# Filling the pipeline of a two-layer graph network: the first graph's V ahead of its Q, and five moved pieces of work

## The chip, the cores and the metric

The kernel runs on one core of one Trainium2 chip. The metric is the device time of one execution in microseconds; lower is better. The five engines of the core are TensorE (PE in the profile; its weight loads have a queue of their own, PEld), VectorE (DVE), ScalarE (ACT), GpSimd (POOL) and SyncE (SP), which issues the transfers. Each engine takes its instructions strictly in the order in which the program lists them, and waits on semaphores where it needs another engine's result.

## The reference

For each of 32 graphs there are 256 nodes with 256 features (`x`) and a weighted adjacency matrix (`adj`). Cut to what matters:

```
h = relu(layernorm(x))
agg = (adj @ h) / max(sum(adj, axis=-1), 1e-6)
x = x + relu(concat([h, agg]) @ W.T)                      # layer 0
h = relu(layernorm(x))
H = (adj != 0);  w = adj[:, 0, :]
Dn = 1 / (H @ w);  Be = 1 / sum(H, axis=nodes)            # 0 where not > 0
conv(h, W, b) = Dn * (H @ (Be * (H.T @ (h @ W.T)))) + b
g = layernorm(relu(conv(h, W1, b1)), gamma, beta)
x = x + h + conv(g, W2, b2)                               # layer 1
```

## The kernel before

All matmuls are made exact to float32 by splitting each operand into a high and a low half (`_hi`, `_lo`) and adding three products: hi·hi, hi·lo, lo·hi. A high half is a ScalarE copy, a low half a subtraction on VectorE or GpSimd. So nearly every tile goes TensorE, ScalarE, VectorE (or GpSimd), TensorE.

Per graph the stages are: `stats_1`, `aggr_1`, `rstd_1` (mean and reciprocal deviation of a row), `centre_xT`, `hT_high`, `hT_low` (the normalised features, transposed), `QV` (h times both halves of `W` at once, 512 columns: Q in the first 256, V in the last), `V_high`, `Q_copy`, `V_low`, `R` (adj times V, with the degree in an added column), `degrees`, `aggregate`, `residual` (which gives x1), `stats_2`, `aggr_2`, `norm2`, `h_2`, `h2_high`, `h2_low`, `A` (H, Be and H.T multiplied together), `uT` (A times h2), `hidden` (uT times W1), `conv1`, `relu_g`, `g_transposed`, `gT_high`, `gT_low`, `q_raw` (times W2) and `y_out`.

The 32 graphs are a software pipeline written out by hand: a round of TensorE's order is `uT(b)`, `R(b+1)`, `A(b+1, 0)`, `hidden(b)`, `A(b+1, 1)`, `y_out(b-1)`, `g_transposed(b, 0)` and `(b, 1)`, `QV(b+2)`, `q_raw(b)`. The function `fill` of each engine lists what stands ahead of the loop: the loading and splitting of the weights and the first stages of graphs 0 to 2 (`g0`, `g1`, `g2`; `g3` is loaded). The change touches the fills alone, apart from the waits named below. All transfers are issued by SyncE, whose order does not change.

In the fill before, TensorE runs `warm_up` transposes, `QV(g0)`, `mean_row(g1)`, `R(g0)`, `A(g0)`, `w2_sums` (four float32 products for the mean of W2), `QV(g1)`, `mean_row(g2)`, `cb_sum` (four float32 products, beta times W2), `uT(g0)`, and then a first round without `uT`. ScalarE copies Q behind V for each half, and `V_low` waits for the semaphore of the Q copy. VectorE has `centre_xT(g1)`, `stats_1(g2)`, `hT_low(g1)` and `aggr_1(g2)` ahead of `degrees(g0)`. GpSimd has all of `w1_low` (the low half of W1) ahead of `norm2(g0)`, and `w2_low` ahead of `y_part(g0)`. PSUM is eight banks, given out by hand (`ps_*`).

Of the kernel before, what the change touches and what calls it, by code (L numbers as in the profile page):

```python
# [48 lines left out]
def gnn_two_layers_kernel(nc, x, xT, adjT, WabT, W1T, b1, gamma, beta, W2T, b2, out):  # L49
# [25 lines left out]
    with ExitStack() as ctx:  # L75
# [77 lines left out]
        ps_mean, ps_cb = bank[6][:, 0:F], bank[7][:, 0:F]  # L153
# [19 lines left out]
        def ps_y(g):  # L173

            if not isinstance(g.round, int) or g.off < B - 3:
# [13 lines left out]
                 "wab_hi_ready wab_ready w1_hi_ready w1_ready w2_scaled w2_sums_ready w2_centred cb_summed cb_ready w2_mean_ready w2g_ready stats3_ready mv3_ready ve_last_ready rstd_last_ready y_last_ready y_last_done w2_hi_ready w2_ready "  # L189
# [10 lines left out]
         wab_hi_ready, wab_ready, w1_hi_ready, w1_ready, w2_scaled, w2_sums_ready, w2_centred, cb_summed, cb_ready, w2_mean_ready, w2g_ready, stats3_ready, mv3_ready, ve_last_ready, rstd_last_ready, y_last_ready, y_last_done, w2_hi_ready, w2_ready,  # L200
# [106 lines left out]
        def _(pool):  # L307
# [15 lines left out]
            def w1_low():  # L323
                pool.wait_ge(w1_hi_ready, 1)
                for k in range(NC):
                    for o in range(2):
                        cols = slice(o * F, (o + 1) * F)
                        i = pool.tensor_tensor(W1_lo[:, k, cols], W1T_raw[:, k, cols], W1_hi[:, k, cols].bitcast(F32),
                                               ALU.subtract)
                i.then_inc(w1_ready, 1)  # L330
# [98 lines left out]
            def fill():  # L429
                constants()  # L430
                rstd_1(g0)
                adj_low(g0)
                rstd_1(g1)
                gamma_mean()
                B_low_first()
                w_low(g0)
                w1_low()
                norm2(g0)
                adj_low(g1)
                rstd_1(g2)  # L440
# [40 lines left out]
        def _(act):  # L481
# [124 lines left out]
            def round_from_adj(b):  # L606
                first, ahead = b.plus(1), b.plus(2)
                if ahead.exists:
                    adj_high(ahead)
                if b.exists:  # L610
                    for c in range(NC):
                        relu_g(b, c)
                if b.exists:
                    gT_high(b, 0)
                if first.exists:
                    A_high(first, 1)
                if b.exists:
                    gT_high(b, 1)
                    mean_3(b)
                if first.exists:  # L620
                    h_2(first)
                if ahead.exists:
                    V_high(ahead, 0)
                    Q_copy(ahead, 0)
                if first.exists:
                    h2_high(first)
                if ahead.exists:
                    Be_high(ahead)
                    V_high(ahead, 1)
                    Q_copy(ahead, 1)  # L630
                if b.exists:
                    squares_3(b)
                if ahead.exists:
                    B_high(ahead)

            def fill():
                hT_high(g0)
                wab_high(0)
                wab_high(1)
                adj_high(g0)  # L640
                V_high(g0, 0)
# [17 lines left out]
                cb_copy()  # L659
# [35 lines left out]
        def _(dve):  # L695
# [9 lines left out]
            def V_low(g, c):  # L705
# [3 lines left out]
                                         op0=ALU.mult, op1=ALU.subtract).then_inc(V_lo_ready, 1)  # L709

# [213 lines left out]
            def fill():  # L924
                stats_1(g0)
                aggr_1(g0)
                centre_xT(g0)
                hT_low(g0)
                wab_low(0)
                wab_low(1)  # L930
                stats_1(g1)
                aggr_1(g1)
                H_T(g0)
                count_1(g0)
                B_e(g0)
# [14 lines left out]
                aggr_2(g0)  # L950
                A_low(g0, 0)
                A_low(g0, 1)
                stats_1(g3)
# [40 lines left out]
                V_low(g2, 1)  # L994

# [71 lines left out]
        def _(pe):  # L1067
# [14 lines left out]
            def w2_sums():  # L1082
                pe.wait_ge(w2_scaled, 1)
                product(ps_mean, [(gamma_n[:, o:o + 1].to_broadcast([P, P]), W2T_raw[:, o, :])
                                  for o in range(HC)]).then_inc(w2_sums_ready, 1)

            def cb_sum():
                pe.wait_ge(A_lo_ready, g0.count(NC))
# [48 lines left out]
            def hidden(g):  # L1137
                pe.wait_ge(uT_lo_ready, g.count(1))
                if not g.plus(-1).exists:
                    pe.wait_ge(w1_ready, 1)  # L1140
# [42 lines left out]
            def QV(g):  # L1183
                pe.wait_ge(hT_lo_ready, g.count(1))
                if not g.plus(-1).exists:
                    pe.wait_ge(wab_ready, NC)
                if g.plus(-1).exists and not (isinstance(g.round, int) and g.off == 1):
# [20 lines left out]
            def round_from_R(b):  # L1208
# [23 lines left out]
            def fill():  # L1232
# [4 lines left out]
                QV(g0)  # L1237
# [7 lines left out]
                cb_sum()  # L1245
# [59 lines left out]
```

## Time and profile before

| | us |
|---|---|
| median of three runs (492.75 to 492.89) | 492.81 |
| the profiled execution, its own time | 492.43 |
| its span in the profile | 490.3 |
| TensorE busy in the span | 479.9 (98%) |
| VectorE, ScalarE, GpSimd busy | 424.6, 382.4, 322.1 |

Times of the trace are microseconds from the start of the span. In a timeline, a row has the start, the duration, the engine, the line, the operation, what it writes and reads, and the count; in brackets stands the idle time of its engine before it, with who ended it. Instructions of one engine overlap a little, and a matmul's duration includes a tail in which the next already runs, so that pace is read from one start to the next.

### The profile page before, as it was taken

The page shows a single profiled execution, that of the slowest core. Times are in us where ns is not written, and L with a number is a line of the kernel's source. Part 1 is how long each engine was busy: PE and PEld are TensorE (multiplying, and loading weights), DVE is VectorE, ACT ScalarE, POOL GpSimd, SP SyncE. Part 2 cuts the span into 40 slices and gives each one's busy share as a digit, 9 for nine tenths or more (in the row PEclk, how much of TensorE's full clock was granted, in tenths as well). Part 3 has the DMA queues.
Part 4 walks back from the last instruction along what each step waited for, and adds up shares of the span by engine and source line. Part 5 has one row for each costly group of instructions (what it writes and reads, how often), then busy time and mean ns, then how long its engine had stood idle before and what let it go on. Part 6 is the DMA issues. An engine that isn't in the chain of part 4 may idle for free.

```text
span 490.3 us, 10961 instructions
## 1 busy us (share of the span) xinstructions
PE 479.9 (98%) x3256; PEld 442.8 (90%) x3256; DVE 424.6 (87%) x1327; ACT 382.4 (78%) x992; POOL 322.1 (66%) x505
## 2 busy tenths in 40 slices
PE   7899999999999999999999999999999999999986
PEld 7788989999999999999999999999999999999975
DVE  5888888998888898888898888899888889888875
ACT  3867887877888877888877788787788787788762
POOL 3686766667766667766666876666776666776533
PEclk9999999999999999999999999999999999999999
DMA  8534543344543344553334554334454334540001
GB/s 274 156 34 76 97 93 83 48 92 75 96 93 91 63 63 75 96 95 91 71 54 79 92 96 92 76 50 91 76 96 93 91 58 70 78 75 23 23 23 43
DMA packets 48725, 39.75 MB, mean 81 GB/s; under 512 B 10816, under 2 KB 48064, under 8 KB 48704
## 3 DMA queue, kind: packets, MB, share of 16 engines
q1 hardware_dynamic: 48704, 39.50, 42.4%
q8 instruction: 10, 0.16, 0.1%
q14 instruction: 11, 0.09, 0.1%
HBM read 27.27 MB, written 8.39 MB: 73 GB/s over the span
## 4 chain that ended last, share of the span: by engine, by line
PE 90%; DVE 4%; ACT 2%; issue 1%; DMA 1%; POOL 1%; SPq 0%; DVEq 0%; POOLq 0%; ACTq 0%
PE bank L1071 79%; PE bank L1168 5%; PE bank L1134 3%; PE bank L1128 3%; DMA WabT_raw<-WabT 1%; DVE g L718 1%; DVE x L803 0%; ACT g L541 0%; DVE stats L810 0%; ACT h L557 0%; DVE hT_lo L738 0%; DVE Wab_lo L698 0%; POOL rstd L361 0%; DVE gT_lo L703 0%; POOL h_lo L372 0%
## 5 line engine op out<-in xcount | busy, mean ns | idle before, releaser
L372 POOL TENSOR_TENSOR h_lo<-h,h_hi 128x512 fp32r<-128x512 f32 x29 | 37.6, 1296 | 71.0 <-ACT h_hi L563 71.0
L1071 PE MATMUL bank<-W_hi,gT_hi 128*128 128x256 f32 x256 | 72.4, 283 | 1.0 <-DVE gT_lo L703 1.0
L1071 PE MATMUL bank<-W_lo,gT_hi 128*128 128x256 f32 x256 | 72.4, 283 | 0.0
L1071 PE MATMUL bank<-W_hi,gT_lo 128*128 128x256 f32 x256 | 72.4, 283 | 0.0
L541 ACT ACTIVATE g<-g 128x512 f32<-128x512 f32 x64 | 40.5, 632 | 22.5 <-DVE g L718 22.0
L525 ACT ACTIVATE gT_hi<-bank 128x512 fp32r<-128x512 f32 x64 | 38.4, 601 | 24.0 <-PE bank L1168 24.0
L1071 PE MATMUL bank<-Wab_hi,hT_hi 128*128 128x512 f32 x128 | 53.3, 416 | 0.5 <-DVE Wab_lo L698 0.5
L703 DVE TENSOR_TENSOR uT_lo<-bank,uT_hi 128x512 fp32r<-128x512 f32 x32 | 22.1, 692 | 36.0 <-ACT uT_hi L529 36.0
L718 DVE SCALAR_TENSOR_TENSOR g<-bank,Dn,b_bc 128x512 f32<-128x512 f32 x64 | 48.0, 750 | 6.0 <-PE bank L1071 3.7
L1071 PEld LDWEIGHTS bank<-W_hi,gT_hi 128*128 128x128 f32 x256 | 49.0, 191 | 2.8 <-issue 1.4
L557 ACT ACTIVATE h<-x,nmr,rstd 128x256 f32<-128x256 f32 x64 | 35.0, 594 | 21.1 <-POOL nmr L363 21.1
L1071 PE MATMUL bank<-Wab_lo,hT_hi 128*128 128x512 f32 x128 | 50.5, 395 | 0.0
L1071 PE MATMUL bank<-W_hi,uT_hi 128*128 128x512 f32 x128 | 50.4, 394 | 0.0
L1071 PE MATMUL bank<-Wab_hi,hT_lo 128*128 128x512 f32 x128 | 50.4, 394 | 0.0
L1071 PE MATMUL bank<-W_hi,uT_lo 128*128 128x512 f32 x128 | 50.3, 393 | 0.0
L1071 PEld LDWEIGHTS bank<-W_lo,gT_hi 128*128 128x128 f32 x256 | 49.0, 191 | 1.3
L1071 PE MATMUL bank<-W_lo,uT_hi 128*128 128x512 f32 x128 | 49.8, 389 | 0.0
L1071 PEld LDWEIGHTS bank<-W_hi,gT_lo 128*128 128x128 f32 x256 | 49.0, 191 | 0.0
L533 ACT ACTIVATE q_hi<-q 128x256 fp32r<-128x256 f32 x64 | 26.8, 418 | 25.0 <-DVE q L713 20.6
L353 POOL TENSOR_TENSOR q_lo<-q,q_hi 128x256 fp32r<-128x256 f32 x62 | 44.8, 744 | 1.6 <-ACT q_hi L533 1.6
L568 ACT ACTIVATE squares<-g,nmean 128x512 f32<-128x512 f32 x62 | 44.3, 724 | 0.0
L703 DVE TENSOR_TENSOR gT_lo<-bank,gT_hi 128x512 fp32r<-128x512 f32 x64 | 43.6, 681 | 0.8 <-ACT gT_hi L525 0.7
(132 smaller groups left out, 1756.0 us busy)
## 6 DMA issues: line engine op xcount, KB each, us to landing
x_s<-x SPq DMA_DIRECT2D x32, 256.0 KB, 2.9
xT_s<-xT SPq DMA_DIRECT2D x32, 256.0 KB, 3.1
adjT_s<-adjT SPq DMA_DIRECT2D x32, 256.0 KB, 2.7
out<-y SPq DMA_DIRECT2D x31, 256.0 KB, 2.2
mean_bc<-mean_row SPq DMA_DIRECT2D x29, 128.0 KB, 6.3
WabT_raw<-WabT SPq DMA_DIRECT2D x2, 256.0 KB, 5.2
W2T_raw<-W2T SPq DMA_DIRECT2D x1, 512.0 KB, 5.7
W1T_raw<-W1T SPq DMA_DIRECT2D x1, 512.0 KB, 6.9
```

The lines of the kernel that those rows point to most:

```text
L353: pool.tensor_tensor(q_lo[:, c, :], q[:, c, :], q_hi[:, c, :].bitcast(F32), ALU.subtract).then_inc(q_lo_ready, 1)
L372: pool.tensor_tensor(h2_lo[:, :, :], h2[:, :, :], h2_hi[:, :, :].bitcast(F32), ALU.subtract).then_inc(h2_lo_ready, 1)
L525: act.activation(gT_hi[:, c, :, :], ps_gT[c], ACT.Copy).then_inc(gT_hi_ready, 1)
L533: act.activation(q_hi[:, c, :], q[:, c, :], ACT.Copy).then_inc(q_hi_ready, 1)
L541: act.activation(g[:, c, :], g[:, c, :], ACT.Relu, accum_out=gsum[:, c:c + 1]).then_inc(g_ready, 1)
L557: i = act.activation(h2[:, c, :], x1[:, c, :], ACT.Relu, scale=rstd2[:, c:c + 1], bias=nmr2[:, c:c + 1])
L568: i = act.activation(squares[:, c, :], g[:, c, :], ACT.Square, scale=HID ** -0.5, bias=nmean3[:, c:c + 1], accum_out=var3[:, c:c + 1])
L703: dve.tensor_tensor(out_, whole, hi.bitcast(F32), ALU.subtract).then_inc(lo_ready, 1)
L718: dve.scalar_tensor_tensor(out=g[:, c, :], in0=ps_w1(g_)[c][:, :], scalar=Dn[g_.slot4][:, c:c + 1], in1=b1_bc[:, :], op0=ALU.mult, op1=ALU ...
L1071: i = pe.matmul(out_[:, 0:rhs.shape[-1]], lhsT, rhs, start=n == 0, stop=n == len(pairs) - 1)
L1128: pe.matmul(ps_A[c][:, 0:N + 2], HT[:, e, part(c)], B_hi[:, e, :], start=e == 0, stop=False)
L1168: i = pe.transpose(ps_gT[c][:, o, :], g[:, c, part(o)], ident[:, :])
```

## The change

1. The first graph's `QV` becomes `QV_first`: 24 products of 256 columns in place of 12 of 512, V's halves of both node chunks first (into banks 2 and 3), then Q's (banks 5 and 6). For V it waits for each half of Wab by itself.
2. ScalarE copies V's two halves first, then Q's; `V_low_first` waits for V's copy and no longer for Q's.
3. `wab_high(0)` stands ahead of `hT_high(g0)` on ScalarE, and `wab_low(0)` ahead of `hT_low(g0)` on VectorE.
4. On VectorE `hT_low(g1)`, `stats_1(g2)` and `aggr_1(g2)` move behind `aggr_2(g0)`; V's low halves stand ahead of `B_e`, and `H_T(g0)` ahead of `aggr_1(g1)`.
5. On GpSimd `w1_low` is cut in two, with `norm2(g0)` between the halves; `gamma_mean` stands behind `w_low(g0)`, `y_part(g0)` ahead of `w2_low`.
6. `cb_sum` moves from ahead of `uT(g0)` to between the two `g_transposed(g0)`, into bank 5; its copy moves behind `gT_high(g0, 1)`. `hidden(g1)` waits for that copy instead of `A(g1, 1)`.

```diff
-        ps_mean, ps_cb = bank[6][:, 0:F], bank[7][:, 0:F]
+        ps_mean, ps_cb = bank[6][:, 0:F], bank[5][:, 0:F]
+        ps_V_first, ps_Q_first = [bank[2], bank[3]], [bank[5], bank[6]]
...
@@ GpSimd, fill @@
                 rstd_1(g1)
-                gamma_mean()
                 B_low_first()
                 w_low(g0)
-                w1_low()
+                gamma_mean()
+                w1_low(0)
                 norm2(g0)
+                w1_low(1)
                 adj_low(g1)
...
                 x1_b2(g0)
+                y_part(g0)
                 w2_low()
-                y_part(g0)
...
@@ ScalarE @@
+            def V_high_first(c):
+                act.wait_ge(rstd1_ready, 1)
+                act.wait_ge(V_first_ready, c + 1)
+                act.activation(V_hi[:, c, 0:F], ps_V_first[c][:, 0:F], ACT.Copy,
+                               scale=rstd1[0][:, c:c + 1]).then_inc(V_first_hi_ready, 1)
...
                     gT_high(b, 1)
+                    if not b.plus(-1).exists:
+                        cb_copy()
                     mean_3(b)
...
             def fill():
+                wab_high(0)
                 hT_high(g0)
-                wab_high(0)
                 wab_high(1)
                 adj_high(g0)
-                V_high(g0, 0)
-                Q_copy(g0, 0)
-                V_high(g0, 1)
-                Q_copy(g0, 1)
+                V_high_first(0)
+                V_high_first(1)
+                Q_copy_first(0)
+                Q_copy_first(1)
...
@@ VectorE, fill @@
                 centre_xT(g0)
+                wab_low(0)
                 hT_low(g0)
-                wab_low(0)
                 wab_low(1)
                 stats_1(g1)
+                H_T(g0)
                 aggr_1(g1)
-                H_T(g0)
+                V_low_first(0)
                 count_1(g0)
+                V_low_first(1)
                 B_e(g0)
                 Be_high(g0)
                 Be_low(g0)
-                V_low(g0, 0)
-                V_low(g0, 1)
                 centre_xT(g1)
-                stats_1(g2)
-                hT_low(g1)
-                aggr_1(g2)
                 degrees(g0)
                 deg_rec(g0)
+                dve.wait_ge(QV_copied, g0.count(NC))
                 aggregate(g0)
                 residual(g0)
                 stats_2(g0)
                 dve.wait_ge(stats2_ready, 1)
                 aggr_2(g0)
+                hT_low(g1)
+                stats_1(g2)
+                aggr_1(g2)
...
@@ TensorE @@
             def A(g, c):
-                elif isinstance(g.round, int) and g.off == 1:
-                    pe.wait_ge(cb_ready, 1)
...
+            def QV_first():
+                pe.wait_ge(hT_lo_ready, 1)
+                hi, lo = hT_hi[0], hT_lo[0]
+                for half, ps in ((slice(F, 2 * F), ps_V_first), (slice(0, F), ps_Q_first)):
+                    for f in range(NC):
+                        if half.start == F:
+                            pe.wait_ge(wab_ready, f + 1)
+                        for c in range(NC):
+                            pe.matmul(ps[c][:, 0:F], hi[:, f, part(c)], Wab_hi[:, f, half], start=f == 0, stop=False)
+                            pe.matmul(ps[c][:, 0:F], hi[:, f, part(c)], Wab_lo[:, f, half], start=False, stop=False)
+                            i = pe.matmul(ps[c][:, 0:F], lo[:, f, part(c)], Wab_hi[:, f, half], start=False,
+                                          stop=f == NC - 1)
+                            if f == NC - 1:
+                                i.then_inc(V_first_ready if half.start == F else QV_ready, 1)
...
                         g_transposed(b, c)
+                        if c == 0 and not done.exists:
+                            cb_sum()
...
                 warm_up(22)
-                QV(g0)
+                QV_first()
                 mean_row(g1)
                 R(g0)
                 A(g0, 0)
...
                 mean_row(g2)
-                cb_sum()
                 uT(g0)
```

VectorE, graph 0's aggregation in the fill, before (`bank1` and `bank2` are R's two halves; `hT_lo1`, `x_s2` and `mv1_0` belong to graphs 1, 2 and 2):

```order
L760 TENSOR_TENSOR zT<-xT_s1,bank0 128x512
L772 BN_STATS stats1<-x_s2 128x6 x2
L738 SCALAR_TENSOR_TENSOR hT_lo1<-zT,hT_hi1 128x512
L778 BN_AGGR mv1_0<-stats1 128x2 x2
L784 TENSOR_SCALAR deg<-bank1 128x1
L784 TENSOR_SCALAR deg<-bank2 128x1
L789 RECIPROCAL rdeg<-deg 128x2
```

With the change, from `stats2` of graph 0 on:

```order
L829 BN_STATS stats2<-x1 128x6 x2
L834 BN_AGGR mv2<-stats2 128x2 x2
L757 SCALAR_TENSOR_TENSOR hT_lo1<-zT,hT_hi1 128x512
L791 BN_STATS stats1<-x_s2 128x6 x2
L797 BN_AGGR mv1_0<-stats1 128x2 x2
L742 TENSOR_SCALAR D<-bank4 128x1
L743 TENSOR_TENSOR A_lo0<-bank4,A_hi0 128x256
```

Three pieces of work have gone from in front of the degrees to behind `mv2`, and so stand in front of everything that VectorE does up to `h2_lo`.

GpSimd, around graph 0's second normalisation (`ve2` to `nmr2`) with the change:

```order
L393 TENSOR_TENSOR B_lo<-adjT_s0,B_hi 128x2
L334 TENSOR_TENSOR gamma_n<-gamma_s,per_hidden 128x4
L328 TENSOR_TENSOR W1_lo<-W1T_raw,W1_hi 128x256 x2
L358 TENSOR_TENSOR ve2<-mv2,eps_ln 128x2
L359 TENSOR_TENSOR nm2<-mv2,neg_one 128x2
L361 TENSOR_TENSOR rstd2<-ve2,neg_half 128x2
L363 TENSOR_TENSOR nmr2<-nm2,rstd2 128x2
L328 TENSOR_TENSOR W1_lo<-W1T_raw,W1_hi 128x256 x2
L367 TENSOR_TENSOR adj_lo<-adjT_s1,adj_hi 128x512
```

Before, all four `W1_lo` stood ahead of `ve2` and `adj_lo` came straight behind `nmr2`; two of the four now stand between them.

## Rows read from the trace of the kernel before

**Rows 1.** Windows: us, busy us and count of PE, PEld, DVE, ACT, POOL; granted clock, DMA share, GB/s.

```profile
12.30:13.60 1.30, 0.01 (x1) 0.00 (x0) 0.54 (x2) 1.30 (x5) 0.72 (x1) 1.00 1.09 370
...
72.00:490.00 418.00, 412.76 (x2835) 382.46 (x2833) 366.38 (x1137) 330.03 (x864) 274.61 (x420) 1.00 0.41 74
```

**Rows 2.** Chain that ended last, in order of time, 14 to 23 us: start, us, what.

```profile
14.92 0.69 DVE hT_lo L738
...
15.91 0.18 DVE rdeg L789
...
18.61 0.04 DVE mv L815
...
18.93 0.20 POOL ve L358
...
22.14 0.70 DVE h_lo L703
```

**Rows 3.** Timeline of PE, 9 to 42 us.

```profile
9.06 0.47 PE L1071 MATMUL bank<-Wab_hi,hT_hi 128*128 128x512 f32 x1 [0.50 <-DVE Wab_lo L698]
...
13.60 0.39 PE L1071 MATMUL bank<-V_hi,adj_hi 128*128 128x258 f32 x1 [1.29 <-DVE V_lo L707]
...
20.85 1.89 PE L1071 MATMUL bank<-W2T_raw,beta_s 128*128 128x256 f32 x8
22.89 0.39 PE L1071 MATMUL bank<-A_hi,h_hi 128*128 128x256 f32 x1
...
29.60 0.66 PE L1168 MATMUL bank<-ident,g 128*128 128x128 f32 x4
30.99 0.66 PE L1168 MATMUL bank<-ident,g 128*128 128x128 f32 x4 [0.73 <-ACT g L541]
...
37.04 0.28 PE L1071 MATMUL bank<-W_hi,gT_lo 128*128 128x256 f32 x1
37.40 0.38 PE L1071 MATMUL bank<-A_hi,h_hi 128*128 128x256 f32 x1
...
40.36 0.40 PE L1128 MATMUL bank<-B_hi,HT 128*128 128x258 f32 x2
40.60 0.72 PE L1134 MATMUL bank<-B_lo,HT 128*128 128x258 f32 x2
41.16 0.39 PE L1071 MATMUL bank<-W_hi,uT_hi 128*128 128x512 f32 x1
```

**Rows 4.** Groups by line, shapes apart, 0 to 41 us: busy us, mean ns.

```profile
L1071 PE MATMUL bank<-W2T_raw,beta_s 128*128 128x256 f32 x8 | 1.9, 379 | 0.0
```

**Rows 5.** Timeline of ACT, 6 to 9 us.

```profile
6.85 1.34 ACT L484 ACTIVATE Wab_hi<-WabT_raw 128x512 fp32r<-128x512 f32 x2
```

**Rows 6.** Timeline of DVE, 13 to 39 us.

```profile
13.06 0.48 DVE L707 SCALAR_TENSOR_TENSOR V_lo<-bank,rstd,V_hi 128x256 fp32r<-128x256 f32 x1 [0.91 <-ACT Q L516]
...
19.54 0.74 DVE L772 BATCH_NORM_STATS2 stats<-x_s 128x6 f32<-128x256 f32 x2
...
20.48 0.39 DVE L823 TENSOR_SCALAR_CACHE_REDUCE HT<-adjT_s 128x256 fp32r<-128x256 f32 x1
...
21.25 0.33 DVE L829 TENSOR_SCALAR cnt<-cnt 128x2 f32<-128x2 f32 x1
...
21.61 0.17 DVE L833 RECIPROCAL Be<-cnt 128x2 f32<-128x2 f32 x1
...
38.42 0.70 DVE L763 TENSOR_TENSOR bank<-xT_s,mean_bc 128x512 f32<-128x512 f32 x1
```

**Rows 7.** Timeline of POOL, 15 to 39 us.

```profile
15.84 2.81 POOL L328 TENSOR_TENSOR W_lo<-W1T_raw,W_hi 128x256 fp32r<-128x256 f32 x4 [1.64 <-ACT W_hi L488]
...
20.28 1.28 POOL L367 TENSOR_TENSOR adj_lo<-adjT_s,adj_hi 128x512 fp32r<-128x512 f32 x1
...
21.79 0.69 POOL L383 TENSOR_TENSOR rstd<-ve,neg_half 128x2 f32<-128x2 f32 x1
...
38.78 0.39 POOL L387 TENSOR_TENSOR ve<-var,eps_ln 128x2 f32<-128x2 f32 x1 [2.49 <-ACT squares L568]
```

More of the change, by code:

```diff
@@ L188, in gnn_two_layers_kernel @@
         names = ("const_zeroed const_ready "
-                 "wab_hi_ready wab_ready w1_hi_ready w1_ready w2_scaled w2_sums_ready w2_centred cb_summed cb_ready w2_mean_ready w2g_ready stats3_ready mv3_ready ve_last_ready rstd_last_ready y_last_ready y_last_done w2_hi_ready w2_ready "
+                 "wab_hi_ready wab_ready w1_hi_ready w1_ready w2_scaled w2_sums_ready w2_centred cb_summed cb_ready w2_mean_ready w2g_ready stats3_ready mv3_ready ve_last_ready rstd_last_ready V_first_ready V_first_hi_ready y_last_ready y_last_done w2_hi_ready w2_ready "
                  "mean1_ready QV_ready R_ready A_ready uT_ready w1out_ready gT_ready q_ready y_ready "
@@ L199, in gnn_two_layers_kernel @@
         (const_zeroed, const_ready,
-         wab_hi_ready, wab_ready, w1_hi_ready, w1_ready, w2_scaled, w2_sums_ready, w2_centred, cb_summed, cb_ready, w2_mean_ready, w2g_ready, stats3_ready, mv3_ready, ve_last_ready, rstd_last_ready, y_last_ready, y_last_done, w2_hi_ready, w2_ready,
+         wab_hi_ready, wab_ready, w1_hi_ready, w1_ready, w2_scaled, w2_sums_ready, w2_centred, cb_summed, cb_ready, w2_mean_ready, w2g_ready, stats3_ready, mv3_ready, ve_last_ready, rstd_last_ready, V_first_ready, V_first_hi_ready, y_last_ready, y_last_done, w2_hi_ready, w2_ready,
          mean1_ready, QV_ready, R_ready, A_ready, uT_ready, w1out_ready, gT_ready, q_ready, y_ready,
@@ L321, in constants, with w1_low @@
                 pool.wait_ge(const_ready, 1)
-            def w1_low():
+            def w1_low(k):
                 pool.wait_ge(w1_hi_ready, 1)
[L325 to L329, printed above, removed]
+                for o in range(2):
+                    cols = slice(o * F, (o + 1) * F)
+                    i = pool.tensor_tensor(W1_lo[:, k, cols], W1T_raw[:, k, cols], W1_hi[:, k, cols].bitcast(F32),
+                                           ALU.subtract)
                 i.then_inc(w1_ready, 1)
@@ L517, in Q_copy, with Q_copy_first @@
                                scale=rstd1[g.slot][:, c:c + 1]).then_inc(QV_copied, 1)
+            def V_high_first(c):
[3 more added lines that the diff above has]
+                               scale=rstd1[0][:, c:c + 1]).then_inc(V_first_hi_ready, 1)
+            def Q_copy_first(c):
+                act.wait_ge(QV_ready, c + 1)
+                act.activation(Q1[:, c, :], ps_Q_first[c][:, 0:F], ACT.Copy,
+                               scale=rstd1[0][:, c:c + 1]).then_inc(QV_copied, 1)
             def A_high(g, c):
@@ L658, in fill @@
                 Q_copy(g1, 1)
-                cb_copy()
                 B_high(g1)
@@ L709, in V_low, with V_low_first @@
                                          op0=ALU.mult, op1=ALU.subtract).then_inc(V_lo_ready, 1)
+            def V_low_first(c):
+                dve.wait_ge(V_first_hi_ready, c + 1)
+                dve.scalar_tensor_tensor(out=V_lo[:, c, :], in0=ps_V_first[c][:, 0:F], scalar=rstd1[0][:, c:c + 1],
+                                         in1=V_hi[:, c, 0:F].bitcast(F32), op0=ALU.mult,
+                                         op1=ALU.subtract).then_inc(V_lo_ready, 1)
             def final_q(g, c):
@@ L950, in fill @@
                 aggr_2(g0)
+                hT_low(g1)
+                stats_1(g2)
+                aggr_1(g2)
                 A_low(g0, 0)
                 A_low(g0, 1)
+                dve.wait_ge(mv1_ready, g2.count(1))
                 stats_1(g3)
@@ L994, in fill @@
                 V_low(g2, 1)
+                dve.wait_ge(cb_ready, 1)
             def stats_3(c):
@@ L1083, in w2_sums @@
                 pe.wait_ge(w2_scaled, 1)
+                pe.wait_ge(QV_copied, g0.count(NC))
                 product(ps_mean, [(gamma_n[:, o:o + 1].to_broadcast([P, P]), W2T_raw[:, o, :])
@@ L1087, in cb_sum @@
             def cb_sum():
-                pe.wait_ge(A_lo_ready, g0.count(NC))
                 product(ps_cb, [(beta_s[:, o:o + 1].to_broadcast([P, P]), W2T_raw[:, o, :])
@@ L1139, in hidden @@
                 if not g.plus(-1).exists:
-                    pe.wait_ge(w1_ready, 1)
+                    pe.wait_ge(w1_ready, NC)
+                elif isinstance(g.round, int) and g.off == 1:
+                    pe.wait_ge(cb_ready, 1)
                 for c in range(NC):
@@ L1184, in QV @@
                 pe.wait_ge(hT_lo_ready, g.count(1))
-                if not g.plus(-1).exists:
-                    pe.wait_ge(wab_ready, NC)
-                if g.plus(-1).exists and not (isinstance(g.round, int) and g.off == 1):
+                if isinstance(g.round, int) and g.off == 1:
+                    pe.wait_ge(QV_copied, g0.count(NC))
+                else:
                     pe.wait_ge(x1_ready, g.plus(-1).count(1))
```

## Prediction

> **What bounds the kernel now.** I read the windows first. From 72 us on TensorE is busy 412.76 of 418 us [rows 1]; so whatever the change brings is settled in the fill, and the end moves by as much as TensorE does once its pauses in the fill are over. The timeline of TensorE shows these pauses. It starts on the first QV at 9.06, rests 1.29 ahead of R(g0) at 13.60, ends `cb_sum` (start 20.85) and waits a little for uT(g0) at 22.89, rests between the two g transposes at 29.60 and 30.99, once more ahead of uT(g1) at 37.40, and in the B_lo products, whose pair at 40.60 lasts 0.72 where the pair before it lasts 0.40 [rows 3]. With `hidden(g1)` at 41.16 the pauses of the fill end. So the question is: **how much earlier than 41.16 does `hidden(g1)` start?**
>
> The chain of waits tells why uT(g0) is as late as 22.89. It goes through VectorE's hT_lo(g1) at 14.92, which stands ahead of the degrees though R needs none of it, then rdeg 15.91, aggr_2 18.61, GpSimd's norm2 from 18.93, ScalarE's h2, and h2_lo at 22.14 [rows 2].
>
> **The start.** Wab lands at 6.85, and ScalarE's copy of a 512-column tile takes some 0.63 [rows 5]. hT_hi now stands behind the first copy: it ends at about 8.0, hT_lo on VectorE (0.69, [rows 2]) at 8.8, and TensorE, 0.15 later, starts at 8.95 instead of 9.06. The 24 products of 256 columns replace 12 of twice the width; 256 columns take 0.12 from start to start (0.24 for a pair, from 40.36 to 40.60 [rows 3]), so 2.9 in all, as before. Gain 0.1.
>
> **R.** V is complete after 12 products, 1.44, and a tail: 10.65. Two V copies end by 11.25, VectorE (busy with H_T until about 11.0) makes both V_lo of 0.48 [rows 6] by 12.0. TensorE itself comes out of Q's products and `mean_row` at 12.15. R starts there instead of at 13.60 [rows 3]: 1.45 sooner.
>
> **VectorE from R to h2_lo.** R's twelve products (1.44), their tail and the degree put rdeg at 13.95, where it was 15.91 [rows 2]: 1.96 sooner. From rdeg to aggr_2 it took 2.70 [rows 2]: aggr_2 at 16.65. Now the three moved pieces come: hT_lo(g1), 0.6 of a step, and stats_1 with aggr_1 of graph 2, which for graph 3 took from 19.54 to 20.48 [rows 6], 0.94. From aggr_2 to H_T(g1) it was 1.87 (18.61 [rows 2] to 20.48 [rows 6]); so H_T starts at 16.65 + 1.87 + 1.54 = 20.06, and `count_1` 0.77 later (20.48 to 21.25 [rows 6]) at 20.83. Of the 1.96, only 0.4 is left.
>
> **What GpSimd does to that.** In the trace `count_1` took 0.33 and ended at 21.58, just behind GpSimd's adj_lo (20.28 + 1.28 = 21.56) [rows 6, 7]. And GpSimd's ve took 0.39 from 38.78, ending just behind VectorE's zT (38.42 + 0.70) [rows 6, 7]. Either engine can hold up the other. So I place adj_lo(g1): mv2 releases norm2 0.32 behind aggr_2 (18.61 to 18.93 [rows 2]), at 16.97; hT_lo(g1), which runs on VectorE until 17.5, holds its first operation until 17.55, some 0.38 more than its own time. What follows norm2 started 1.35 behind it (18.93 [rows 2] to 20.28 [rows 7]): that is now the second half of W1_lo, at 18.70. Four such pieces took 2.81 [rows 7], two 1.40; adj_lo runs from 20.10 to 21.38 and holds `count_1` to 21.40. Then h2_lo can start, as before, 0.20 behind the end of `count_1` (21.61 + 0.17 against 21.58 [rows 6]): **21.60**. h2_hi is long there: 3.53 behind aggr_2 before [rows 2], so about 20.6 even with the hold-up. uT(g0) follows h2_lo by 0.75 (22.14 [rows 2] to 22.89 [rows 3]): **22.35, a gain of 0.54**.
>
> The two bounds: unhindered, `count_1` (0.16 shorter) leads to h2_lo at 21.2 and uT(g0) at 21.95; and nothing is gained at uT(g0) if VectorE is later by 0.5 somewhere. I take 22.35, as the two hold-ups stand in rows.
>
> One more hold-up is possible. GpSimd's next work is `rstd_1(g2)`, whose power of 0.69 [rows 7] now comes at about 21.6. If it held h2_lo as adj_lo held `count_1`, h2_lo would start at 22.3, uT(g0) at 23.05. Before, the power ran from 21.79 to 22.48 [rows 7], h2_lo started at 22.14 and still took 0.70 [rows 2]; so the sum goes without it. The Trainium skill ("SBUF — State Buffer", "Who interferes with whom") speaks against the change there: a VectorE instruction with two inputs in SBUF and a GpSimd instruction that reads SBUF share a port, and the later one waits out the earlier; by that rule the hold-up would come, and 0.7 more with it.
>
> **cb_sum.** Its eight records last 1.89 with the last one's tail [rows 3]; with 0.379 each [rows 4] they step by 0.216, so it costs 1.73. Before, it stood in front of uT(g0), which h2_lo released anyway: taking it away there gives nothing more. Now it stands between the transposes. From uT(g0) to the first it is 6.71 (22.89 to 29.60 [rows 3]), without a pause: 29.06. The first takes 0.49, cb_sum 1.73: the second starts at 31.28, where it was 30.99. The pause of some 0.9 is filled and 0.8 is lost. So by then the change is **0.29 behind**. Everything that released the second transpose before (conv1, relu_g) comes 0.5 sooner and no longer matters.
>
> **What the first round gives back.** From there to the last q_raw nothing waited: 37.04 [rows 3] becomes 37.28 (the second transpose saves 0.05 by not waiting), and uT(g1) can follow at 37.40, the time it had before. But before it had a first step of 0.22 for a wait on h2_lo; now h2_lo(g1) is there, since y_part no longer waits for w2_low's four pieces and norm2(g1) starts when mv2 is there: 0.1. The B_lo pair waited 0.32 (0.72 less 0.40 [rows 3]) as ScalarE was late with uT_hi; its queue is about 0.6 sooner, TensorE not, so this pause goes. `hidden(g1)` starts at 37.40 + 28 products of 0.12 = 40.75 instead of 41.16: **0.4 gained**.
>
> Nothing else is seen to cost: all transfers keep their order and SyncE's queue; w1_low's second half is done by 20.1 and needed only by `hidden(g0)`, behind uT, R and A; QV(g1) waits for hT_lo(g1) until 17.6, a new pause that is hidden behind VectorE's way to h2_lo (without that cover all of it, some 1.3, would be lost); cb's copy stands on ScalarE in front of h_2(g1), which waits for norm2 anyway, and `hidden(g1)` asks for it only at 40.75.
>
> **The sum.** The profiled execution took 492.43, 0.38 under the median of the runs. 492.81 − 0.4 = **492.4 us**. 0.2% is 1 us, and about what a measurement of this kernel can tell from no change; I forecast no change that counts.
>
> **Rivals.**
> - *The whole of R's lead comes through.* If VectorE reached h2_lo as soon as h2_hi is there (its moved pieces behind each other's waits), h2_lo would start 3.53 behind aggr_2, at 20.2, uT(g0) at 20.95, 1.4 sooner than in the forecast: 491.0. For it: the chain did run through ScalarE before [rows 2]. Against: the count of VectorE's steps, 4.95 from aggr_2 to h2_lo where the chain needs 3.53.
> - *The moved pieces eat everything.* VectorE is later by 0.5, or GpSimd's power holds h2_lo: uT(g0) at 22.9 to 23.05, cb_sum's 0.8 lost, the first round's 0.7 given back, 492.9 to 493.1. The change would then not do what it says. For it: two hold-ups of this kind stand in the rows. Against: h2_lo's own 0.70 [rows 2].
> - *Slower: the clock.* R, A and w2_sums end at about 16.3 (1.44, eight products of 0.12, and 1.73, behind 12.15), so TensorE pauses twice within 6 us, 1.3 (to 17.6) and 1.6 (20.7 to 22.35), with QV(g1) between. Through the single pause of 1.3 before, the granted clock stood at 1.00 [rows 1], its 2.4 GHz level. If it fell to 1.2 GHz behind the second pause, uT(g0) and R(g1), 24 products or 2.9 us, would take twice that: 492.4 + 2.9 = 495.3. It decides from the point where the granted clock in the windows behind 22 us reads below 1.00. The Trainium skill ("TensorE: Matmul & The Clock Gate", "Part 1: The HAM clock gate") says that an idle TensorE is put back to the lower level. Against it: TensorE still works about half of that stretch.
>
> **How the numbers follow.** Forecast with its bounds (492.0 to 492.8): 0.70. The whole lead (491.0): 0.12. All eaten (492.9 to 493.1): 0.12. Clock (495.3): 0.06. The range must take in the forecast's bounds and the third case, and half way to 491.0: 491.4 to 493.3 leaves out the clock and most of the second case. Faster by over 0.2% (under 491.8): 0.12; slower by over 0.2% (over 493.8): 0.06; within: 0.82.
>
> **What would show it.** Right: R(g0) at about 12.15, rdeg near 13.95, `count_1` of g1 long and ending with adj_lo near 21.4, uT(g0) near 22.35, no pause around the eight beta products between the transposes, uT(g1) near 37.4, B_lo's pair at 0.40, `hidden(g1)` near 40.75. Wrong: uT(g0) before 21.7 or after 22.9; a pause left in the first round; a granted clock under 1.00; or pauses of TensorE that are new behind 41 us.

## The result and the profile after

The changed kernel takes **491.32 us** (14 runs, 490.68 to 491.90) where the kernel before took 492.82 beside it: a ratio of 0.9967, interval 0.9960 to 0.9974. It is faster by 1.5 us, 0.33%; 492.4 was forecast, and "faster by over 0.2%" had 0.12. The profiled execution took 491.11, its span is 489.0.

The first products and the pauses of TensorE stand in its timeline (the answers to [rows 3]):

```profile
8.27 0.39 PE L1224 MATMUL bank<-Wab_hi,hT_hi 128*128 128x256 f32 x1 [0.31 <-DVE hT_lo L757]
...
11.53 0.39 PE L1093 MATMUL bank<-V_hi,adj_hi 128*128 128x258 f32 x1
...
17.11 0.50 PE L1093 MATMUL bank<-Wab_hi,hT_hi 128*128 128x512 f32 x1 [1.06 <-DVE hT_lo L757]
...
21.80 0.39 PE L1093 MATMUL bank<-A_hi,h_hi 128*128 128x256 f32 x1 [1.41 <-DVE h_lo L716]
...
28.51 0.66 PE L1190 MATMUL bank<-ident,g 128*128 128x128 f32 x4
29.01 1.89 PE L1093 MATMUL bank<-W2T_raw,beta_s 128*128 128x256 f32 x8
30.74 0.60 PE L1190 MATMUL bank<-ident,g 128*128 128x128 f32 x4
...
39.93 0.40 PE L1154 MATMUL bank<-B_lo,HT 128*128 128x258 f32 x2
40.17 0.39 PE L1093 MATMUL bank<-W_hi,uT_hi 128*128 128x512 f32 x1
```

QV starts at 8.27 (forecast 8.95), R(g0) at 11.53 (12.15), uT(g0) at 21.80 (22.35), `hidden(g1)` at 40.17 (40.75). All are some 0.6 earlier than forecast, and so is what comes first: Wab's landing. The chain of waits of the changed kernel (start, us, what) has it in its third line here, from 1.77 to 6.23; ScalarE's copy starts on it, 0.59 sooner than in [rows 5]:

```profile
1.26 0.45 SPq L239
1.72 0.05 issue
1.77 4.47 DMA WabT_raw<-WabT
6.23 0.02 issue
6.26 0.64 ACT Wab_hi L485
```

The hold-ups between VectorE and GpSimd came where they were placed. VectorE's and GpSimd's timelines (the answers to [rows 6, 7]):

```profile
16.40 0.66 DVE L757 SCALAR_TENSOR_TENSOR hT_lo<-zT,hT_hi 128x512 fp32r<-128x512 f32 x1
...
20.41 0.55 DVE L848 TENSOR_SCALAR cnt<-cnt 128x2 f32<-128x2 f32 x1
...
21.08 0.67 DVE L716 TENSOR_TENSOR h_lo<-h,h_hi 128x512 fp32r<-128x512 f32 x1
```

```profile
16.57 0.55 POOL L358 TENSOR_TENSOR ve<-mv,eps_ln 128x2 f32<-128x2 f32 x1 [0.57 <-DVE mv L834]
...
19.65 1.29 POOL L367 TENSOR_TENSOR adj_lo<-adjT_s,adj_hi 128x512 fp32r<-128x512 f32 x1
...
21.16 1.13 POOL L383 TENSOR_TENSOR rstd<-ve,neg_half 128x2 f32<-128x2 f32 x1
```

norm2's first operation waits out hT_lo(g1) (0.55, to 17.12, where hT_lo(g1) ends at 17.06), `count_1` ends just behind adj_lo (20.96 against 20.94), and h2_lo is not held: it is there first, and GpSimd's power waits for it (1.13 instead of 0.69). The granted clock stays at 1.00, its 2.4 GHz level, through both pauses.

What was overlooked lies at 67 us, far behind `hidden(g1)`. TensorE's timeline there, of the kernel before and then of the changed one:

```profile
66.69 0.28 PE L1071 MATMUL bank<-W_lo,gT_hi 128*128 128x256 f32 x1
66.81 0.28 PE L1071 MATMUL bank<-W_hi,gT_lo 128*128 128x256 f32 x1
67.14 0.38 PE L1071 MATMUL bank<-A_hi,h_hi 128*128 128x256 f32 x1
67.36 0.28 PE L1071 MATMUL bank<-A_lo,h_hi 128*128 128x256 f32 x1
```

```profile
65.82 0.28 PE L1093 MATMUL bank<-W_hi,gT_lo 128*128 128x256 f32 x1
65.94 0.28 PE L1093 MATMUL bank<-A_hi,h_hi 128*128 128x256 f32 x1
66.06 0.28 PE L1093 MATMUL bank<-A_lo,h_hi 128*128 128x256 f32 x1
```

The starts step by 0.12; before, uT(g3) came 0.33 behind the product in front of it and its second product 0.22 behind that, 0.31 too much. The five later pauses are small; at 125 us the kernel before, in its second profile, steps by 0.19 behind uT's first product in place of 0.12:

```profile
125.27 0.28 PE L1071 MATMUL bank<-W_hi,gT_lo 128*128 128x256 f32 x1
125.39 0.35 PE L1071 MATMUL bank<-A_hi,h_hi 128*128 128x256 f32 x1
125.58 0.28 PE L1071 MATMUL bank<-A_lo,h_hi 128*128 128x256 f32 x1
```

In busy time hardly anything shows, as the modelled ends of the products overlap the pauses. The chain of waits of the kernel before tells how it comes about:

```profile
55.87 1.40 PE bank L1071 x6
57.27 0.03 issue
57.30 0.02 DVEq L717
57.32 0.40 issue
57.72 0.07 DVE g L718
```

TensorE has released conv1 at 57.27, VectorE's queue (DVEq) is through with conv1's wait, L717, at 57.32, and conv1 starts only 0.40 later, with nothing that the profile shows to wait for. From there it goes through `residual`, norm2 and h2 to uT(g3). The same conv1, the first of the loop's body, starts 0.24 to 0.27 behind VectorE's work in front of it at 116, 174, 233, 291 and 349 us; in the changed kernel it is 0.16 at most. There the first one starts 0.14 behind the aggregation's end (56.24):

```profile
55.37 0.87 DVE L813 SCALAR_TENSOR_TENSOR bank<-bank,rdeg,Q 128x256 f32<-128x256 f32 x2
56.38 0.75 DVE L737 SCALAR_TENSOR_TENSOR g<-bank,Dn,b_bc 128x512 f32<-128x512 f32 x1
```

### The profile page after: what moved, and what is told of

It reads as the page before. It is cut to its first block, busy times and chain, and to the rows that moved or that the text cites. A ratio compares the mean times of both kernels' runs of the same rounds, so it can differ in the third digit from the quotient of the medians.

```text
span 489.0 us, 10988 instructions
## 1 busy us (share of the span) xinstructions
PE 478.6 (98%) x3268; PEld 442.4 (90%) x3268; DVE 425.1 (87%) x1327; ACT 382.5 (78%) x992; POOL 322.8 (66%) x505
## 4 chain that ended last, share of the span: by engine, by line
PE 93%; DVE 4%; DMA 1%; ACT 1%; issue 1%; SPq 0%; DVEq 0%
PE bank L1093 81%; PE bank L1190 5%; PE bank L1154 3%; PE bank L1148 3%; DMA WabT_raw<-WabT 1%; DVE stats L829 0%; DVE x L822 0%; DVE g L737 0%; ACT g L553 0%; DVE stats L791 0%; DVE gT_lo L716 0%; PE bank L1224 0%; DVE hT_lo L757 0%; DVE A_lo L743 0%; DVE q L1028 0%
## 5 line engine op out<-in xcount | busy, mean ns | idle before, releaser
L1093 PE MATMUL bank<-Wab_hi,hT_hi 128*128 128x512 f32 x124 | 51.5, 416 | 1.1 <-DVE hT_lo L757 1.1
L1093 PE MATMUL bank<-Wab_lo,hT_hi 128*128 128x512 f32 x124 | 49.0, 395 | 0.0
L1093 PE MATMUL bank<-Wab_hi,hT_lo 128*128 128x512 f32 x124 | 48.9, 394 | 0.0
```

The source lines that it names most:

```text
L1093: i = pe.matmul(out_[:, 0:rhs.shape[-1]], lhsT, rhs, start=n == 0, stop=n == len(pairs) - 1)
```

## The experiments

Each ratio is to the kernel before, run beside. Of the change's parts, four are undone below; the moves on GpSimd and the separate banks of the first graph's halves were not undone.

**What repeats.** Both kernels once more, unchanged.

> The kernel before once more, to see which of its rows repeat. In its first profile the first half of Wab landed at 6.83 us, and ScalarE was busy with hT_hi until 6.74, so that the landing cost 0.09 at most; TensorE started QV at 9.06 and paused a last time ahead of uT of graph 3 at 67 us. Theory 1 (the start): the landing moves by 0.6 us from one execution to the next by chance, but the start stays at 8.97 to 9.06 wherever Wab lands before 6.74, since ScalarE has hT_hi first. Theory 2 (the pause at 67 us is the kernel's own): it is there again, 0.2 to 0.4 us long, at 66.8 to 67.4. Rival to both: the start moves with the landing one for one (8.4 for a landing at 6.2), the pause at 67 us is missing, and the median is as near to 491.3 as to 492.8. By theories 1 and 2 the ratio is 1.000 (0.999 to 1.001).

> The changed kernel once more. Theory 1: its first product follows Wab's first landing, as ScalarE copies that half first: 8.27 us where it lands at 6.23 (landing + 2.04), 8.95 where it lands at 6.85. Theory 2: no pause of TensorE over 0.15 us behind 41 us, ahead of uT of graph 3 in particular; distance to the kernel before 1.3 to 1.6 us, ratio 0.9967 to 0.9975. Rival (the first measurement met early landings by chance): with a landing at 6.8 the start is 8.95, hidden(g1) 40.75, and the time 492.0, a ratio of 0.9985.

The kernel before: 491.91 us beside 491.89, ratio 1.0001 (0.9992 to 1.0010); conv1's lag and the pause at 66.9 us are there again. Its start moved to 8.82 with an earlier landing, so theory 1's 8.97 was too late, but not by as much as the rival's 8.4. The changed kernel: 490.38, ratio 0.9967 (0.9955 to 0.9980); in this profile Wab landed at 6.99 and TensorE started at 9.03, landing + 2.04 as in the first one, with `hidden(g1)` at 40.72. This execution took 491.57 and the others of the kernel 489.82 to 490.52. So the landing is an accident of each execution; the removed lag is not.

**The order of Wab and hT** (undone):

```diff
             def fill():
-                wab_high(0)
                 hT_high(g0)
+                wab_high(0)
...
-                wab_low(0)
                 hT_low(g0)
+                wab_low(0)
```

> Undoes the order of Wab's first half and hT's, on ScalarE and VectorE, and nothing else. Theory 1: the start was gained not by this order but by the products that need one half of Wab alone. ScalarE does hT_hi from 6.15 to 6.78, Wab_hi from 6.75 or its landing (6.85), VectorE hT_lo to 7.5 and the first Wab_lo to 8.2: first product at 8.2 to 8.3 whether Wab lands at 6.2 or 6.8; the second Wab_lo ends at 8.9, six products (0.7) behind the start, so no pause there over 0.1. Time that of the change within 0.3 us: 491.0 to 491.5, ratio 0.9965 to 0.9975. Rival (this order carries the earlier start): first product at 8.9 to 9.0, all behind it 0.6 to 0.7 later, hidden(g1) at 40.8, 491.9 to 492.1, ratio 0.998 to 0.9985.

490.14 us, ratio 0.9966 (0.9952 to 0.9979): theory 1 holds, the order carries nothing that the time shows. The first product came at 8.59, later than expected, since the warm-up transposes themselves lasted that long; `hidden(g1)` at 40.53.

**cb's sum** ahead of uT(g0) again, with its old bank and copy:

```diff
                 mean_row(g2)
+                cb_sum()
                 uT(g0)
...
-                        if c == 0 and not done.exists:
-                            cb_sum()
```

> Puts cb_sum back in front of uT(g0), with its bank and its copy's place of before; all else is the changed kernel's. Theory 3 (the sum's place is worth little): cb_sum fills TensorE's wait for h2_lo and ends at about 21.9, so uT(g0) starts at 21.8 to 22.0 as now; the second pair of g transposes waits again for the relu, with a pause of 0.8 to 0.9, and starts at 29.9 to 30.1, 0.7 sooner than with the sum between; the lead is lost again by hidden(g1), which waits for uT_hi in ScalarE's queue, at 40.1 to 40.4. Time 491.0 to 491.6, ratio 0.9965 to 0.9977. Rival (the sum's place carries the gain): uT(g0) at 22.5 or later, hidden(g1) behind 40.8, 492.0 or more, ratio over 0.9983.

490.20 us, ratio 0.9966 (0.9952 to 0.9979). uT(g0) at 21.76, second transposes at 29.96 with a pause of 0.79, `hidden(g1)` at 39.96: theory 3. From uT(g0) to `hidden(g1)` it took 18.20, with the sum between the transposes 18.37, so the sum's new place costs 0.17 in the fill, too little for the time to show. With this and the order of Wab undone together:

> Undoes the two parts whose undoing alone cost nothing: hT's high half stands ahead of Wab's again, and cb_sum ahead of uT(g0). What is left of the change is the halves in their own banks, V's first, R's chain first on VectorE and GpSimd, and the waits. Theory (the two undone parts carry nothing): first product at 8.5 to 8.6 for any landing of Wab up to 6.8, hidden(g1) at 39.9 to 40.1, time within 0.4 us of the change or below it, ratio 0.996 to 0.9967. Rival (they stand in for each other, so that undoing both costs what neither cost alone): hidden(g1) at 40.5 or later, ratio over 0.9975.

491.03 beside 492.51, ratio 0.9970 (0.9959 to 0.9982), `hidden(g1)` at 40.02: neither part is worth anything that the time shows. The third place for the sum, behind `w2_sums`:

```diff
                 w2_sums()
+                cb_sum()
                 QV(g1)
```

> Puts cb_sum right behind w2_sums, in bank 0, where TensorE waits over 1 us for hT_lo(g1) anyway; its copy follows the mean's on ScalarE. Theory 7 (the eight products between the transposes cost what they take, minus the pause they fill; in TensorE's first wait they cost nothing at uT(g0)): QV(g1) 0.7 later, uT(g0) as in the change, the second pair of g transposes 0.7 sooner with a pause ahead of it, hidden(g1) 0.1 to 0.4 sooner as it is then held by ScalarE's uT_hi and B_lo; time 0.1 to 0.4 us under the change, ratio 0.996 to 0.9967. Rival (QV(g1) is what uT(g0) or the first round hangs on): uT(g0) 0.3 or more later, ratio over 0.9975.

490.61, ratio 0.9972 (0.9963 to 0.9982), second transposes at 30.44, `hidden(g1)` at 40.43 for a start at 8.92, 0.29 sooner than in the repeated change, 0.11 of it by the start. The time shows no gain.

**V ahead of Q** (undone: Q's half first, in the products and the copies):

```diff
-                for half, ps in ((slice(F, 2 * F), ps_V_first), (slice(0, F), ps_Q_first)):
+                for half, ps in ((slice(0, F), ps_Q_first), (slice(F, 2 * F), ps_V_first)):
```

> Undoes the order of the first graph's halves: Q's products and copies first, then V's; own banks and all else stay. Theory 5 (R's lead is what the fill gains): V is complete 1.44 later, so R starts some 1.3 later, at the first product + 4.5 instead of + 3.26 (13.0 for a start at 8.5), aggr_2 at about 17.7, the three moved VectorE pieces, H_T and count_1 behind it, h2_lo at about 22.3, uT(g0) at 22.8 to 23.1 instead of 21.8 to 22.2, hidden(g1) 0.7 to 1.0 later; time up by 0.7 to 1.0 against the change, ratio 0.9982 to 0.9988. Rival (the lead is eaten on VectorE anyway, and the gain is elsewhere): hidden(g1) within 0.2 of the change's for the same start, ratio 0.9963 to 0.9972.

491.57 beside 492.05, ratio 0.9993 (0.9984 to 1.0002). R(g0) at 13.21, uT(g0) at 23.45, `hidden(g1)` at 41.81: theory 5, and more than it said, about 1.2 us. This part carries what the fill gains; without it `hidden(g1)` is 0.65 later than in the kernel before (41.16), for a landing within 0.05 of that kernel's.

**VectorE's three pieces** ahead of the degrees again:

```diff
                 centre_xT(g1)
+                stats_1(g2)
+                hT_low(g1)
+                aggr_1(g2)
                 degrees(g0)
...
                 aggr_2(g0)
-                hT_low(g1)
-                stats_1(g2)
-                aggr_1(g2)
```

> Undoes the order on VectorE: stats_1(g2), hT_low(g1) and aggr_1(g2) stand ahead of the degrees again; the first graph's V half is still first. Theory 6 (VectorE's sum is the same either way, so this part is worth little): aggr_2 comes 0.6 to 0.9 later, at about 17.0, but the three pieces no longer stand between it and h2_lo; uT(g0) at 21.7 to 22.2 for a start at 8.3, time within 0.2 us of the change, ratio 0.9963 to 0.9972. Rival (this part carries the gain, as the degrees are released 0.6 to 0.9 sooner by it): uT(g0) 0.6 to 0.9 later than the change's, hidden(g1) 0.5 to 0.8 later, ratio 0.998 to 0.9985.

493.29, ratio 1.0020 (1.0010 to 1.0029): slower than the kernel before, and neither theory had it. uT(g0) came at 21.83, as theory 6 said; then TensorE ran at a lower clock. The windows of this kernel (busy us and count of PE, PEld, DVE, ACT, POOL; granted clock, DMA share, GB/s):

```profile
18.00:20.00 2.00, 0.67 (x4) 0.28 (x3) 1.93 (x10) 1.29 (x3) 1.92 (x5) 1.00 0.12 39
20.00:22.00 2.00, 0.17 (x1) 0.17 (x2) 1.77 (x7) 2.00 (x7) 1.92 (x4) 1.00 0.51 132
22.00:24.00 2.00, 2.00 (x12) 2.00 (x13) 2.00 (x5) 0.78 (x2) 2.00 (x4) 0.61 0.40 135
24.00:26.00 2.00, 2.00 (x12) 2.00 (x11) 1.24 (x3) 0.60 (x1) 2.00 (x5) 0.54 0.12 39
26.00:28.00 2.00, 2.00 (x14) 1.79 (x14) 1.50 (x6) 1.74 (x3) 1.92 (x2) 1.00 0.90 123
```

hT_lo(g1) was early, so QV(g1) followed at once (15.30) and TensorE then had one pause of 3.16 us up to 21.83, where the change has two, of 1.06 and 1.41. From uT(g0) to the first g transposes it took 8.20 instead of 6.71. So the clock cost 1.49 here. The profiled execution took 491.83, so what makes the median another 1.46 longer is not in this trace. But 11 of the 12 executions have a mean granted clock of 0.993 to 0.997; the one at 0.999 is the fastest, 491.09. This is the forecast's "slower" rival, at the place it named, but behind one long pause and not behind two; in the change the wait for hT_lo(g1) splits the pause. The same kernel shows what adj_lo does to h2_lo:

```profile
20.46 1.31 DVE L716 TENSOR_TENSOR h_lo<-h,h_hi 128x512 fp32r<-128x512 f32 x1 [0.23 <-ACT h_hi L575]
```

```profile
19.97 1.27 POOL L367 TENSOR_TENSOR adj_lo<-adjT_s,adj_hi 128x512 fp32r<-128x512 f32 x1
21.19 0.65 POOL L379 TENSOR_TENSOR ve<-mv,eps_ln 128x2 f32<-128x2 f32 x1
```

h2_lo began inside adj_lo and took 1.31 instead of 0.67; the next GpSimd operation then waited for h2_lo.

**The lag of conv1.** The lag is the time that conv1 starts late. The change adds three waits to VectorE's program, all met long before they are reached. First these three alone, in the kernel before:

```diff
                 deg_rec(g0)
+                dve.wait_ge(QV_copied, g0.count(NC))
                 aggregate(g0)
...
                 A_low(g0, 1)
+                dve.wait_ge(mv1_ready, g2.count(1))
                 stats_1(g3)
...
                 V_low(g2, 1)
+                dve.wait_ge(cb_ready, 1)
```

> The kernel before with the three waits that the change adds to VectorE's program and nothing else of it: on the Q copies ahead of aggregate(g0), on mv1 ahead of stats_1(g3), on cb at the fill's end. All three are met long before they are reached, so they wait for nothing. Theory 4 (the place in VectorE's program): in the kernel before, the first conv1 of the loop's body starts 0.49 behind VectorE's work in front of it at 57.5 us, and 0.24 to 0.27 at 116, 174, 291 and 349 us, where the changed kernels show 0.10 to 0.16; the delay belongs to where that instruction stands in VectorE's program, and three waits more move it away. Then conv1's lag is 0.10 to 0.16 each time, TensorE's pause of 0.31 at 66.9 us and those of 0.07 at 125, 184, 243, 301 and 359 us are gone, the fill stays as before (start 8.8 to 9.1, uT(g0) 22.6 to 22.9), and the time falls by 0.31 + 5 x 0.07 = 0.66 us, ratio 0.9987 (0.998 to 0.9992). Rival (the lag comes from how the engines stand to each other behind the fill, so from the change's other parts): lag, pauses and time stay, ratio 1.000.

491.45 beside 492.05, ratio 0.9990 (0.9981 to 0.9998). The lag and the pauses are gone; the fill is the old one (first product 9.54 after a late landing, 7.39, and `hidden(g1)` 41.69). Then the third wait alone, the second alone, the first two, and three others at the end of the fill:

> The kernel before with one of the three waits alone, the last (on cb, at the end of VectorE's fill), which is met long before. Theory 4 (the place in VectorE's program, and one place is enough): the lag of conv1 at 57.5 us and once in each of the five later passes goes, as with three waits; time 0.5 to 0.7 under the kernel before, ratio 0.9987 to 0.999. Rival (one wait is too small a move, or the two others did it by delaying VectorE in the fill): the lag stays at 0.49 and 0.24 to 0.27, ratio 1.000.

> The kernel before with the wait on mv1 ahead of stats_1(g3) alone. Theory 4b (one place more is enough, as the instruction ahead of conv1 then takes the delay while VectorE still works on aggregate): lag gone, ratio 0.9987 to 0.999. Theory 4c (two places are needed): lag 0.49 and 0.24 to 0.27 as before, ratio 1.000.

> The kernel before with the first two of the change's three VectorE waits (on the Q copies ahead of aggregate(g0), on mv1 ahead of stats_1(g3)), without the one on cb. The one on cb alone left conv1's lag as it was. Theory 4a (each of these two stands ahead of an instruction that waits already and so takes a place of its own in VectorE's program; the one on cb does not): the lag goes, all passes 0.10 to 0.16, pause at 67 us gone, ratio 0.9987 to 0.999. Rival (all three are needed, or only the sum of their delays): lag as before, ratio 1.000.

```diff
                 V_low(g2, 1)
+                dve.wait_ge(cb_ready, 1)
+                dve.wait_ge(w1_hi_ready, 1)
+                dve.wait_ge(w2_scaled, 1)
```

> The kernel before with three waits at the end of VectorE's fill, on cb, on W1's high half and on gamma's scaling, all met long before; none of the change's other two waits. Theory 4 (places count, not what is waited for or where in the fill): two of the three take places of their own, the lag goes, ratio 0.9987 to 0.999. Rival (the wait on the Q copies or on mv1 itself does it, by what it holds up in the fill): lag as before, ratio 1.000.

| waits added | us | ratio to before | conv1 behind aggregate at 57 and 116 us |
| --- | --- | --- | --- |
| cb | 492.70 | 1.0001 (0.9992 to 1.0010) | 0.47, 0.27 |
| mv1 | 491.89 | 1.0001 (0.9992 to 1.0010) | 0.47, 0.27 |
| Q copies, mv1 | 491.36 | 0.9991 (0.9982 to 1.0000) | 0.15, 0.15 |
| all three of the change | 491.45 | 0.9990 (0.9981 to 0.9998) | 0.13, 0.11 |
| three others, at the end | 491.20 | 0.9984 (0.9975 to 0.9993) | 0.12, 0.11 |

VectorE's timeline with the wait on mv1 alone, and then with the three others:

```profile
56.09 0.88 DVE L794 SCALAR_TENSOR_TENSOR bank<-bank,rdeg,Q 128x256 f32<-128x256 f32 x2
57.44 0.75 DVE L718 SCALAR_TENSOR_TENSOR g<-bank,Dn,b_bc 128x512 f32<-128x512 f32 x1 [0.47 <-PE bank L1072]
```

```profile
56.15 0.88 DVE L794 SCALAR_TENSOR_TENSOR bank<-bank,rdeg,Q 128x256 f32<-128x256 f32 x2
57.15 0.75 DVE L718 SCALAR_TENSOR_TENSOR g<-bank,Dn,b_bc 128x512 f32<-128x512 f32 x1
```

Theories 4, 4a and 4c hold; 4b falls, and so does the guess in the run with cb alone that one place is enough. In the kernel before, neither what is waited for nor where in the fill decides: two or three waits take the lag away, either of the two tried alone does not. By the medians they are worth 0.58 to 0.74 us, where theory 4 said 0.66. The Trainium skill ("Vector Engine (DVE) Microarchitecture Reference", "1.2 Instruction fetch and dispatch (NX sequencer)") says that an instruction is 64 bytes long and that its own bytes hold its wait. It is an inference from this, not the page's word, that a second wait takes an instruction of its own; the counts above agree with it, but no run here shows the length of the program. What stalls at that place is open: from 54 to 58 us and from 100 to 400 us the trace of the kernel before shows no packet on the instruction queues, and yet the lag is there. That these waits, and not another move in VectorE's fill, take the lag out of the changed kernel is likely but not shown: taking their places out of it was not tried.

**A further step.** h2_lo now waits for VectorE's own queue, so stats_1(g3) and aggr_1(g3) were put behind conv1(g0), and adj_lo(g1) ahead of W1_lo's second half (on the kernel with hT first):

```diff
                 A_low(g0, 1)
-                dve.wait_ge(mv1_ready, g2.count(1))
-                stats_1(g3)
-                aggr_1(g3)
                 H_T(g1)
...
                 conv1(g0, 1)
+                dve.wait_ge(mv1_ready, g2.count(1))
+                stats_1(g3)
+                aggr_1(g3)
...
-                w1_low(1)
                 adj_low(g1)
                 rstd_1(g2)
+                w1_low(1)
```

> Adds a step to the change with hT's high half first: stats_1(g3) and aggr_1(g3) go behind conv1(g0), so that h2_lo follows ScalarE's h2_hi (20.5 us) and not VectorE's own queue, and GpSimd does adj_lo(g1) and rstd_1(g2) ahead of the second half of W1_lo, so that no long GpSimd work runs when h2_lo starts. Theory 8 (VectorE's queue and the hold-up by adj_lo are what set h2_lo): h2_lo at 20.5 to 20.7 and 0.7 long, uT(g0) at 21.2 to 21.5, 0.7 to 0.9 sooner for the same start; of this 0.3 to 0.8 is left at hidden(g1) (39.7 to 40.2), time 0.3 to 0.8 us under the change, ratio 0.9952 to 0.9962. Rival (another GpSimd piece holds h2_lo as long): h2_lo 1.0 or longer, uT(g0) at 21.9 or later, ratio as the change's or higher.

> The kernel h2_early with cb_sum right behind w2_sums. Theory: QV(g1) ends 0.4 later, at 20.7, still ahead of h2_lo's end, so uT(g0) stays at 21.2 to 21.5; the second pair of g transposes is no longer behind cb_sum and comes 0.7 sooner; hidden(g1) is then held by ScalarE's queue, 39.4 to 40.0; time 0 to 0.4 us under h2_early. Rival (V's copies of graph 1 are late by it, so R(g1) pauses): a pause of 0.3 or more ahead of R(g1), and no gain on h2_early.

493.15, ratio 1.0011 (1.0003 to 1.0020), and 493.18, 1.0013 (1.0004 to 1.0022): both theories fell. h2_lo was at 20.06 and 0.69 long, uT(g0) at 20.81, as hoped; but `hidden(g1)` came at 41.87. The chain of waits of h2_early ahead of it:

```profile
32.46 6.90 DMA mean_bc<-mean_row
39.35 0.03 issue
...
41.13 0.69 DVE uT_lo L716
41.82 0.04 issue
41.87 1.20 PE bank L1093 x4
```

SyncE's next request in the fill stores the means of g3. It went out at 29.92 instead of 20.11 (the kernel with hT first alone), as it waits for aggr_1(g3), and all behind it on that queue with it: the spread means at 32.46 instead of 24.75. centre_xT(g3) waited for them with uT_lo(g1) behind it on VectorE. In the second kernel the clock also fell, to 0.50 from 32 to 34 us, behind a pause of 2.12. No version beat the change by more than the intervals allow.

## Why the prediction missed

- **The steps from R to uT(g0) were right.** With the 0.59 of the landing taken off each forecast, rdeg (13.47), aggr_2 (16.24), norm2, adj_lo and h2_lo are within 0.2 of their places, uT(g0) and `hidden(g1)` within 0.05. Undoing V's lead costs 1.2 us, so it was right that this part carries the fill; undoing the order of Wab, or cb's place, costs nothing that the time shows.
- **The start was mis-sized.** "Wab lands at 6.85" was read from one execution. Over the profiled runs the copy that waits for it started between 6.05 and 7.69. For a landing as in the first profile of before (6.83) the repeated change (6.99, `hidden(g1)` 40.72) gives a start at 8.87 and `hidden(g1)` at 40.56: a gain of 0.60 where 0.4 was forecast, as the start is 0.08 sooner than summed and R follows it by 3.06 instead of 3.20. Where Wab lands early, the change starts at landing + 2.04 (8.27) if the warm-up transposes have ended by then (with cb's sum ahead they ended later: 8.49), while the kernel before did not come under 8.82.
- **The step that failed is "with `hidden(g1)` at 41.16 the pauses of the fill end".** Not so: conv1's lag at 57.3 us cost 0.31 at 67 us and some 0.07 in each of five later passes, 0.66 together, a term that the sum put at nothing. In the changed kernel the lag is gone. In the kernel before, two or three more waits alone remove it, for 0.0009 to 0.0016 of the time, 0.4 to 0.8 us. The trace of the kernel before held it, in the chain's 0.40 of "issue" and the step of 0.33 at 67 us. But TensorE's timeline was read to 42 us, and what the busy time from 72 us on was taken to say, that no pause is left to gain there, does not follow from it: pauses of 0.07 lie in that stretch unseen.
- **How the two terms add up.** 0.60 and 0.66 are 1.26 of the 1.5 measured; the other 0.2 is not assigned, and single executions differ by more. The first profiles of the two kernels show only 0.31 of the 0.66: from `hidden(g1)` to the last `hidden` they take 434.53 and 434.22. But TensorE's pace differs between executions: the five rounds from `hidden(g25)` to `hidden(g30)`, which have no lag, take 72.75 and 72.81 us there. Of two executions that both take 72.65 for these rounds, the one with the lag (the wait on mv1 alone) takes 434.16 and the one without (three waits) 433.37.
- **The rivals.** The whole lead (491.0) came nearest in time, but by luck, as it was wrong in kind: VectorE's pieces did stand behind aggr_2 as counted. The clock did not fall in the change, but did one edit away from it, where the trace shows a cost of 1.49 for the 2.9 named. The hold-up of h2_lo by the power, which the Trainium skill's rule ("SBUF — State Buffer", "Who interferes with whom") would have brought if the power came first, did not come, as h2_lo was first; where adj_lo was first, h2_lo ended 0.53 behind it (21.77 against 21.24), where the rule, with h2_lo's own 0.67, gives 0.67; the measurement decides, and in the kernel before h2_lo took its usual 0.70 although the power was first [rows 2, 7].

## What to carry to other kernels

Before saying that a change ends at some point, look behind that point for steps between the bounding engine's starts that are longer than their kind, and at every "issue" piece of the chain: what sits there can be removed by accident. A stretch that is busy all through can still hold small pauses, so read it by the steps from start to start. A gain of tenths of a microsecond from a start that hangs on one transfer needs that landing from more than one execution. Moving a piece of work on one engine moves what another engine's queue, a transfer queue above all, has behind it, and may join two harmless pauses of TensorE into one that lowers its clock.

## What the runs showed of the hardware

- An instruction of VectorE started some 0.35 late once and 0.13 late in later passes of a loop; with two or three more waits ahead of it in VectorE's fill it did not, with one more it still did.
- TensorE kept a granted clock of 1.00 through pauses of 1.06 and 1.41 us with QV(g1) between them, and it fell to 0.54 behind one of 3.16 in another order of the same work.
- Three waits that are met at once cost the fill under 0.1 us: from the first product to `hidden(g1)` it is 32.15 with them and 32.10 without.
